# First attention of a fused two-layer kernel: decays folded into scaled copies of q and k, masks for half of the steps

## The chip, the cores and the metric

The kernel runs on the 8 cores of one Trainium2 chip. Each core computes one batch element of 2048 rows by 1024 features, with no exchange between cores. The metric is the device time in microseconds of the slowest core.

## What is computed

A layer is an attention and a feed-forward part, each added to its input behind a layer norm. Layer 0 has an attention whose scores are multiplied by a decay of the distance between query and key, and a linear layer with weights and inputs rounded to fp6 blocks. Layer 1 has a plain attention and a gated network in fp4. Only the first attention matters here (S = 2048, 16 heads of 64):

```python
attn_scores = jnp.einsum('bhqd,bhkd->bhqk', q, k) / jnp.sqrt(jnp.float32(D))
time_diffs = jnp.abs(t[:, None] - t[None, :])
dp = jnp.clip(decay_params, 0.01, 0.9999)
decay_masks = dp[:, :, None, None] ** time_diffs[None, None, :, :]     # two decays per head
mix = jax.nn.softmax(mix_weights, axis=-1)
decay_mask = jnp.einsum('hnqk,hn->hqk', decay_masks, mix)
attn_probs = jax.nn.softmax(attn_scores * decay_mask[None], axis=-1)
out = jnp.einsum('bhqk,bhkd->bhqd', attn_probs, v)
```

A decay to the power of a distance can be split where the query lies in one half of the sequence and the key in the other: dp^(q - k) = dp^(q - 1024) times dp^(1024 - k).

## The kernel before

`heads` is one function for both attentions (`layer` 0 and 1). It writes five instruction streams, one per engine, which meet only through semaphores. Each engine works strictly in the order of its stream.

The preamble of layer 0 (about 0 to 125 us): for each of 16 row tiles, SyncE loads x (`load_x`), VectorE takes the layer-norm statistics (`stats`) and normalises (`normalise`), TensorE transposes (L738), ScalarE copies to `u_fm`, and TensorE makes v (L749). Between the tiles VectorE advances the fp6 rounding of the first feed-forward weight, 8 units of 7 steps in `quant_fp6` (L113 to L144), whose loads and stores stand on GpSimd's queue, and ScalarE and VectorE build a table of decays (`table`, four pieces) that goes to device memory (`gtab`) and comes back per head as the mask source `emask`.

The steady part: 8 head pairs, each with 4 query blocks of 512 and 16 key chunks of 128, so 512 steps g = 64 hp + 16 qb + kc. A block is 16 steps. A step is:

- TensorE, `scores` (L794, L795): two matmuls, one per head, 64 partitions by 128 columns (64*128), side by side in the rows of the array, into `psS[g % 2]`, 128 keys by 2 x 512 queries. It waits until the buffer has been read: in layer 0 by the mask (`mk`), in layer 1 by the exponential (`ex`).
- VectorE, layer 0 only (L618): scores times decays into `msk`. Layer 1 has no mask.
- ScalarE (L719 in layer 0, L724 in layer 1): the exponential into `ebf`.
- TensorE, `weighted` (L805 to L811), three steps later in layer 0 (`LAG`), two in layer 1: two matmuls of 128*64 with v into `pA` and two with ones into `pB`, the sums.

Between them TensorE projects q and k of the next head pair into `pj` (L764, L766, pairs of 128*64 matmuls): `PROJECT_AT` gives the chunks (one pair of matmuls each) of each of the 16 steps, 16 in a block. A group of 8 chunks is copied by ScalarE (`qk_copy`, L663). Once a block ScalarE takes the reciprocal of the sums as exp(-ln) (L708, L712), VectorE multiplies `pA` by it (`weigh`, L591), and GpSimd adds the bias (L438). In layer 1, VectorE makes the copies (L602) and the fp4 rounding.

The order inside TensorE's stream is what the prediction walks through:

```python
for g in range(NSTEP + LAG):
    if g < NSTEP:
        scores(g)
        if g < NSTEP - 64:
            for d, c in (PROJECT_AT, PROJECT_BY_RECIP)[layer][g % 16]:
                qk_project(8 + g // 16 * 2 + d, c)
    if g >= LAG:
        weighted(g - LAG)
```

Of the kernel before, what the change touches and what calls it, by code (L numbers as in the profile page):

```python
# [61 lines left out]
class Common:  # L62


    def __init__(self, nc):
# [251 lines left out]
def build_fused():  # L317
# [56 lines left out]
def heads(nc, dv, pre, layer, cm, dram, x_d, prep, next_qk=()):
# [45 lines left out]
    lnd, rc, at, biased = sem("sums_log"), sem("recip"), sem("attn_weighted"), sem("attn_biased")  # L420
    if layer == 0:
# [9 lines left out]
        em_in = [sem(f"emask_in{i}") for i in range(2)]  # L431

    def gpsimd_heads(g):
        def bias(b):
# [9 lines left out]
        for hp in range(NHP):  # L444
            if hp == 0 and layer == 0:
                g.wait_ge(u_s, 2)
            if hp == 1 and layer == 0:
                prep.sync_units(g, 0, len(prep.units))
            if layer == 0:
                for b in range(max(4 * hp - 12, 0), max(4 * hp - 8, 0)):  # L450
                    bias(b)
            if hp == 2 and layer == 0:
                prep.sync_end(g)
                g.dma_start(out=cm.wo[0][:].rearrange("p (c f) -> p c f", c=NC),
# [1228 lines left out]
```

## Time and profile before

| | us |
|---|---|
| median of 3 runs | 2313.77 (2313.64 to 2314.73) |
| span of the profiled execution, slowest core | 2316.4 (cores from 2294.1) |
| first attention, first mask to last exponential | about 139 to 766 |
| second attention | about 1014 to 1602 |
| busy: TensorE, VectorE, ScalarE, GpSimd | 2043.9, 1881.5, 1583.6, 499.0 |

The profiled execution has no time of its own apart from its span, so the span is set beside the median. Rows give a start in us from the span's start, a length, the engine (PE is TensorE, DVE VectorE, ACT ScalarE, POOL GpSimd), the line, and the tiles by the program's names. "x5" merges five instructions; the length then reaches from the start of the first to the end of the last, or is their sum. What stands in brackets is how long the engine stood idle before, and who released it. The end of a matmul is modelled.

### The profile page before, as it was taken

The numbers are of one execution on the slowest core, as the hardware profiler recorded it, in microseconds if no ns is written. First come the engines' busy times: TensorE is split into PE (matmuls) and PEld (weight loads), VectorE is DVE, ScalarE is ACT, GpSimd is POOL, SyncE is SP. The second block draws the span as 40 slices with busy tenths as digits, with TensorE's granted clock in tenths as the row PEclk, the third lists the DMA queues.
The fourth block names the chain that finished last, engine by engine and source line by source line (L and its number), as shares of the span: only waits on it lengthen the run. The fifth ranks groups of instructions, "written<-read, shape, count | busy, mean of one in ns | idle before, by whom it ended". The sixth has DMA issues, their size and how long they took to land. (4 is left out here: it accounts for less than half of the span.)

```text
span 2316.4 us, 43159 instructions; the slowest of 8 cores (2294.1 to 2316.4 us)
## 1 busy us (share of the span) xinstructions
PE 2043.9 (88%) x12872; PEld 810.8 (35%) x12960; DVE 1881.5 (81%) x2603; ACT 1583.6 (68%) x1980; POOL 499.0 (22%) x374
## 2 busy tenths in 40 slices
PE   4799999999998599989999999998775999999998
PEld 2333333333322244433333333322432444444444
DVE  5759999999999578758888999881766888888886
ACT  3569999999999356559999999996652433333333
POOL 0111011100001333302323232330321222222221
PEclk9999999999999799999999999998987999999999
DMA  8642022112104433114444543325664011011100
GB/s 190 183 60 42 5 45 45 37 10 46 36 13 44 91 92 92 65 54 104 104 115 104 140 117 94 110 72 117 210 203 78 10 37 37 19 37 37 37 20 28
DMA packets 118783, 172.59 MB, mean 75 GB/s; under 512 B 71552, under 2 KB 75648, under 8 KB 118416
## 3 DMA queue, kind: packets, MB, share of 16 engines
q1 hardware_dynamic: 79296, 146.75, 21.7%
q0 software_dynamic: 39264, 23.07, 7.5%
q8 instruction: 114, 1.87, 0.3%
q14 instruction: 109, 0.89, 0.1%
HBM read 135.07 MB, written 43.65 MB: 77 GB/s over the span
## 5 line engine op out<-in xcount | busy, mean ns | idle before, releaser
L618 DVE TENSOR_TENSOR a_msk<-a_psS,a_emask 128x1024 f32<-128x1024 f32 x512 | 589.0, 1217 | 45.5 <-PE a_psS L795 25.9
L719 ACT ACTIVATE a_ebf<-a_msk 128x1024 bf16<-128x1024 f32 x512 | 523.5, 1050 | 31.9 <-DVE a_msk L618 13.5
L724 ACT ACTIVATE a_ebf<-a_psS 128x1024 bf16<-128x1024 f32 x512 | 502.7, 1027 | 29.9 <-PE a_psS L795 13.2
L794 PE MATMUL a_psS<-a_qb,a_kb 64*128 64x512 bf16 x1024 | 394.0, 385 | 53.7 <-DVE a_msk L618 27.7
L805 PE MATMUL a_pA<-a_ebf,c_v_all 128*64 128x512 bf16 x1024 | 397.9, 389 | 17.1 <-ACT a_ebf L719 16.8
L806 PE MATMUL a_pA<-a_ebf,c_v_all 128*64 128x512 bf16 x1024 | 399.3, 390 | 0.0
L795 PE MATMUL a_psS<-a_qb,a_kb 64*128 64x512 bf16 x1024 | 397.4, 388 | 0.0
L811 PE MATMUL a_pB<-a_ebf,c_ones 128*64 128x512 bf16 x1024 | 391.2, 382 | 0.0
L810 PE MATMUL a_pB<-a_ebf,c_ones 128*64 128x512 bf16 x1024 | 390.0, 381 | 0.6 <-ACT a_lsum L708 0.2
L764 PE MATMUL a_pj<-c_u_fm,c_wqk 128*64 128x512 bf16 x960 | 334.1, 396 | 19.7 <-DVE a_kb L602 7.8
L766 PE MATMUL a_pj<-c_u_fm,c_wqk 128*64 128x512 bf16 x960 | 335.9, 398 | 0.0
L794 PEld LDWEIGHTS a_psS<-a_qb,a_kb 64*128 64x128 bf16 x1024 | 94.4, 92 | 479.7 <-issue 479.7
L296 POOL TENSOR_TENSOR p_wqb<-p_q,p_scale 128x1024 bf16<-128x1024 bf16 (+1 forms) x76 | 152.8, 2027 | 421.6 <-DVE p_q L287 421.5
L1496 ACT ACTIVATE f_a<-f_y 128x512 bf16<-128x512 f32 (+1 forms) x128 | 77.2, 604 | 209.0 <-DVE f_y L1429 208.8
L1355 POOL TENSOR_TENSOR f_qb<-f_q,f_bm 128x512 bf16<-128x512 bf16 (+1 forms) x128 | 129.0, 1008 | 387.5 <-DVE f_q L1447 352.7
L1595 PE MATMUL f_pd<-c_wd,f_hqT 128*128 128x512 bf16 x686 | 185.0, 415 | 4.7 <-DVE r_xt L1388 2.4
L1574 PE MATMUL f_pg<-f_wgT,f_xqT 128*128 128x512 bf16 x766 | 175.1, 372 | 2.1 <-ACT f_sg L1504 1.1
L438 POOL TENSOR_SCALAR c_attn<-a_mean,a_bv 128x512 bf16<-128x512 f32 x32 | 50.0, 1564 | 558.0 <-DVE a_mean L591 558.0
L1580 PE MATMUL f_pu<-f_wuT,f_xqT 128*128 128x512 bf16 (+1 forms) x739 | 164.8, 362 | 1.5
L764 PEld LDWEIGHTS a_pj<-c_u_fm,c_wqk 128*64 128x64 bf16 x960 | 91.9, 107 | 189.6 <-issue 177.0
L805 PEld LDWEIGHTS a_pA<-a_ebf,c_v_all 128*64 128x64 bf16 x1024 | 110.6, 108 | 124.4 <-issue 112.7
L810 PEld LDWEIGHTS a_pB<-a_ebf,c_ones 128*64 128x64 bf16 x1024 | 112.3, 110 | 69.7 <-issue 14.1
(165 smaller groups left out, 3398.3 us busy)
## 6 DMA issues: line engine op xcount, KB each, us to landing
a_emask<-a_gtab SPq DMA_DIRECT2D x16, 992.0 KB, 9.2
xs<-r_xt SPq DMA_DIRECT2D x30, 512.0 KB, 4.5
r_xt<-xs SPq DMA_DIRECT2D x30, 512.0 KB, 4.4
p_wch<-f_wd SPq DMA_DIRECT2D x32, 352.0 KB, 4.0
p_wch<-f_wg SPq DMA_DIRECT2D x22, 512.0 KB, 5.1
p_wch<-f_wu SPq DMA_DIRECT2D x22, 512.0 KB, 4.7
r_xt<-x SPq DMA_DIRECT2D x16, 512.0 KB, 5.2
y<-r_xt SPq DMA_DIRECT2D x16, 512.0 KB, 2.9
```

The lines of the kernel that those rows point to most:

```text
L618: v.tensor_tensor(m3, p3, e3, ALU.mult).then_inc(mk, 1)
L719: s.activation(out=ebf[g % NE][:], in_=msk[g % NM][:], func=AF.Exp).then_inc(ex, 1)
L724: s.activation(out=ebf[g % NE][:], in_=psS[g % 2][:], func=AF.Exp, scale=np.float32(0.125)).then_inc(ex, 1)
L764: pe.matmul(pqk(i)[0:64, :], wqk[hp % 2][:, w0:w0 + 64], u, start=(c == 0), stop=(c == NC - 1), tile_position=(0, 0))
L766: inst = pe.matmul(pqk(i)[64:128, :], wqk[hp % 2][:, w0 + 64:w0 + 128], u, start=(c == 0), stop=(c == NC - 1), tile_position=(0, 64))
L794: pe.matmul(psS[g % 2][:, 0:512], k[0:64, ksl], q[0:64, qsl], start=True, stop=True, tile_position=(0, 0))
L795: pe.matmul(psS[g % 2][:, 512:1024], k[64:128, ksl], q[64:128, qsl], start=True, stop=True, tile_position=(64, 0)).then_inc(sc, 1)
L805: pe.matmul(pA[b % 2][0:64, :], v_all[:, vb:vb + 64], e[:, 0:512], start=first, stop=last, tile_position=(0, 0))
L806: pe.matmul(pA[b % 2][64:128, :], v_all[:, vb + 64:vb + 128], e[:, 512:1024], start=first, stop=last, tile_position=(0, 64))
L810: pe.matmul(pB[0:64, :], ones[:, 0:64], e[:, 0:512], start=first, stop=last, tile_position=(0, 0))
L811: pe.matmul(pB[64:128, :], ones[:, 0:64], e[:, 512:1024], start=first, stop=last, tile_position=(0, 64)).then_inc(pvd, 1)
L1595: inst = pe.matmul(pd[:, fs * 512:(fs + 1) * 512], hqT[m % 3][:, ic * 128 - i0:ic * 128 - i0 + 128], wd[:, w0 + fs * 512:w0 + (fs + 1) * 512],
```

## The change

In the first attention only:

- **Near and far steps.** Steps are reordered by `key_chunk`: even g takes a key chunk of the query's own half of the sequence (near), odd g one of the other half (far). Near steps are as before, with a mask. In far steps VectorE does nothing; ScalarE takes the exponential from `psS` directly.
- **Far operands.** GpSimd multiplies each 512 columns of q and k by factors of the two decays (`scale_far`: four instructions of 64x512, bf16 times f16, reversed in the first half), into `far[n][h2]`, where both decays are stacked in 128 partitions; a single buffer. TensorE's far scores are four matmuls of 128*64 in place of two of 64*128.
- **Semaphores.** Near scores wait for the mask of two steps earlier, far scores for the exponential of two steps earlier and, at six steps of a head pair, for the far operands (`fd`).
- **Moved.** The copies of q and k and the reciprocal go from ScalarE to VectorE: a plain copy of the sums (`sums_copy`), the DVE reciprocal in two halves of 256 (`recip`), then `weigh` at step 10. The fp6 rounding goes from the preamble into the blocks (7 steps in each two blocks until it is done), its loads and stores from GpSimd's to SyncE's queue. `woT` is loaded at head pair 5.
- **Tables.** The mask table shrinks from 4095 to 2047 distances (two pieces), per head pair 480 KB instead of 992 KB a head; a second table of factors `ftab` is written and read. The tables are made earlier in the preamble.
- **Projection.** `PROJECT_FIRST` replaces `PROJECT_AT`.
- **Last feed-forward part:** it reuses existing semaphores, with counts carried on.

```diff
+HALF = T // 2
+NG = 2 * HALF - 1
+PROJECT_FIRST = [[], [], [], [(0, c) for c in range(5)], [(0, 5)], [(0, 6)], [(0, 7)], [], []] + \
+    [[(1, c)] for c in range(6)] + [[(1, 6), (1, 7)]]
+FAR = [(1, 2), (0, 0), (1, 3), (0, 1), (1, 0), (0, 2), (1, 1), (0, 3)]
+def key_chunk(layer, g):
+    qb, s = g // 16 % 4, g % 16
+    if layer == 1:
+        return s
+    return 8 * (qb // 2 ^ s % 2) + s // 2
+def near(g):
+    return g % 2 == 0
+def nears(g):
+    return g // 2 + 1
...
     def gpsimd_heads(g):
+        def scale_far(n):
+            hp, (j, ts) = n // 8, FAR[n % 8]
+            g.wait_ge(qe, 8 * hp + GROUPS[0].index((j, ts)) + 1)
+            g.wait_ge(fac_in[hp % 2], 32 * (hp // 2 + 1))
+            if n >= 8:
+                g.wait_ge(biased, n // 2 - 3)
+            if hp:
+                g.wait_ge(sc, 64 * (hp - 1) + (((16, 32, 48, 64)[ts]) if j == 0 else (64, 64, 32, 32)[ts]))
+            for h2 in range(2):
+                for i in range(2):
...
+                    inst = g.tensor_tensor(far[j][h2][i * 64:(i + 1) * 64, ts * 512:(ts + 1) * 512],
+                                           qkb[j][hp % 2][h2 * 64:(h2 + 1) * 64, ts * 512:(ts + 1) * 512],
+                                           bass.AP(f.tensor, f.offset + i * HALF + first, [f.ap[0], [step, 512]]),
+                                           ALU.mult)
+            inst.then_inc(fd, 1)
...
+            for b in range(4 * NHP):
+                hp, qb = b // 4, b % 4
...
+                for n in range(2 * b + 4, min(2 * b + 6, 8 * NHP)):
+                    scale_far(n)
+                if b:
+                    bias(b - 1)
+            bias(4 * NHP - 1)
...
     def sync_heads(sp):
+            for hp in range(2, NHP):
+                prep.sync_units(sp, 2 * hp - 4, 2 * hp - 2)
                 load_emask(sp, hp)
...
     def vector_heads(v):
-                if t >= 4:
-                    advance(units, 4)
+        def sums_copy(b):
+            v.wait_ge(pvd, 16 * (b + 1))
+            v.tensor_scalar(lsum[:], pB[:], 0.0, None, ALU.add).then_inc(lnd, 1)
+        def recip(b, half):
+            v.wait_ge(lnd, b + 1)
+            v.reciprocal(rec[:, half * 256:(half + 1) * 256], lsum[:, half * 256:(half + 1) * 256]).then_inc(rc, 1)
...
+                if not near(g):
+                    continue
+                m = nears(g) - 1
...
                 v.wait_ge(sc, g + 1)
-                if g >= NM:
-                    v.wait_ge(ex, g - NM + 1)
+                if m >= NM:
+                    v.wait_ge(ex, g - 2 * NM + 1)
                 v.tensor_tensor(m3, p3, e3, ALU.mult).then_inc(mk, 1)
-                if kc == 4 and g >= 16:
-                    weigh(g // 16 - 1)
+                if s == 0 and b and 2 * b + 7 < 8 * NHP:
+                    qk_copy(2 * b + 7)
+                if s == 6 and 2 * b + 8 < 8 * NHP:
+                    qk_copy(2 * b + 8)
+                if s == 2 and b:
+                    sums_copy(b - 1)
+                if s in (4, 8) and b:
+                    recip(b - 1, s // 8)
+                if s == 10 and b:
+                    weigh(b - 1)
+                if s == 12:
+                    advance(units, (1, 1)[b % 2])
+                if s == 14:
+                    advance(units, (4, 1)[b % 2])
...
     def scalar_heads(s):
-                s.wait_ge(mk, g + 1)
-                s.activation(out=ebf[g % NE][:], in_=msk[g % NM][:], func=AF.Exp).then_inc(ex, 1)
-                if g % 8 == 7 and g < NSTEP - 64:
-                    qk_copy(g // 8 + 8)
+                if near(g):
+                    s.wait_ge(mk, nears(g))
+                    s.activation(out=ebf[g % NE][:], in_=msk[(nears(g) - 1) % NM][:], func=AF.Exp).then_inc(ex, 1)
+                else:
+                    s.wait_ge(sc, g + 1)
+                    s.activation(out=ebf[g % NE][:], in_=psS[g % 2][:], func=AF.Exp).then_inc(ex, 1)
...
     def tensor_heads(pe):
-        scores_read = mk if layer == 0 else ex
+        far_need = {1: 2, 9: 3, 17: 4, 33: 6, 41: 7, 49: 8}
         def scores(g):
...
-            if g >= 2:
-                pe.wait_ge(scores_read, g - 1)
+            if g >= 2 and layer == 0 and near(g):
+                pe.wait_ge(mk, nears(g - 2))
+            elif g >= 2:
+                pe.wait_ge(ex, g - 1)
+            if layer == 0 and not near(g):
+                if g % 64 in far_need:
+                    pe.wait_ge(fd, 8 * hp + far_need[g % 64])
+                for h2 in range(2):
+                    for i in range(2):
+                        k0 = kc * 128 + i * 64
+                        inst = pe.matmul(psS[g % 2][i * 64:(i + 1) * 64, h2 * 512:(h2 + 1) * 512],
+                                         far[1][h2][:, k0:k0 + 64], far[0][h2][:, qsl], start=True, stop=True,
+                                         tile_position=(0, i * 64))
+                inst.then_inc(sc, 1)
+                return
```

## Rows read from the trace of the kernel before

**Rows 1.** Stretches: length, busy us (instructions) by engine, clock, DMA share, GB/s.
```profile
232.00:290.00 58.00, 53.85 (x380) 17.66 (x380) 55.94 (x51) 54.47 (x60) 4.69 (x3) 1.00 0.04 5
...
696.00:754.00 58.00, 46.32 (x292) 13.29 (x290) 57.33 (x53) 53.60 (x56) 9.17 (x8) 1.00 0.40 40
```

**Rows 2.** Page, costliest groups: busy us, mean ns, idle before and its releaser.
```profile
L618 DVE TENSOR_TENSOR a_msk<-a_psS,a_emask 128x1024 f32<-128x1024 f32 x512 | 589.0, 1217 | 45.5 <-PE a_psS L795 25.9 <-ACT a_ebf L719 19.1
L719 ACT ACTIVATE a_ebf<-a_msk 128x1024 bf16<-128x1024 f32 x512 | 523.5, 1050 | 31.9 <-DVE a_msk L618 13.5
L724 ACT ACTIVATE a_ebf<-a_psS 128x1024 bf16<-128x1024 f32 x512 | 502.7, 1027 | 29.9 <-PE a_psS L795 13.2
```

**Rows 3.** Timeline of DVE, first attention: start, us, instruction, idle before and its releaser.
```profile
165.35 0.68 DVE L591 TENSOR_TENSOR a_mean<-a_pA,a_rec 128x512 f32<-128x512 f32 x1
...
734.51 15.92 DVE L618 TENSOR_TENSOR a_msk<-a_psS,a_emask 128x1024 f32<-128x1024 f32 x14
...
751.79 0.68 DVE L591 TENSOR_TENSOR a_mean<-a_pA,a_rec 128x512 f32<-128x512 f32 x1
...
768.48 0.69 DVE L591 TENSOR_TENSOR a_mean<-a_pA,a_rec 128x512 f32<-128x512 f32 x1 [3.56 <-ACT a_rec L712]
```

**Rows 4.** Timeline of PE, second attention, one step.
```profile
1230.26 0.40 PE L764 MATMUL a_pj<-c_u_fm,c_wqk 128*64 128x512 bf16 x1
...
1230.50 0.38 PE L805 MATMUL a_pA<-a_ebf,c_v_all 128*64 128x512 bf16 x1
...
1230.72 0.38 PE L810 MATMUL a_pB<-a_ebf,c_ones 128*64 128x512 bf16 x1
...
1231.03 0.39 PE L794 MATMUL a_psS<-a_qb,a_kb 64*128 64x512 bf16 x1
...
1231.35 0.40 PE L764 MATMUL a_pj<-c_u_fm,c_wqk 128*64 128x512 bf16 x1
```

**Rows 5.** Timeline of all engines where one released another, first attention.
```profile
138.85 0.39 PE L795 MATMUL a_psS<-a_qb,a_kb 64*128 64x512 bf16 x1
...
139.35 2.36 DVE L618 TENSOR_TENSOR a_msk<-a_psS,a_emask 128x1024 f32<-128x1024 f32 x2 [24.80 <-PE a_psS L795]
...
140.67 1.06 ACT L719 ACTIVATE a_ebf<-a_msk 128x1024 bf16<-128x1024 f32 x1 [0.97 <-DVE a_msk L618]
...
763.88 2.19 ACT L719 ACTIVATE a_ebf<-a_msk 128x1024 bf16<-128x1024 f32 x2
...
766.21 0.38 PE L805 MATMUL a_pA<-a_ebf,c_v_all 128*64 128x512 bf16 x1 [0.51 <-ACT a_ebf L719]
```

**Rows 6.** Timeline of ACT where exponentials follow back to back.
```profile
163.07 3.88 ACT L719 ACTIVATE a_ebf<-a_msk 128x1024 bf16<-128x1024 f32 x4
...
1551.33 14.74 ACT L724 ACTIVATE a_ebf<-a_psS 128x1024 bf16<-128x1024 f32 x16
```

**Rows 7.** Groups by line and shape, DVE and POOL.
```profile
L602 DVE TENSOR_SCALAR a_kb<-a_pj,a_bk 128x512 bf16<-128x512 f32 x31 | 22.9, 740 | 25.4 <-DMA a_bv<-a_bv_pc 15.0 <-PE a_pj L766 10.4
...
L271 DVE RECIPROCAL p_bm<-p_scale 128x64 f32<-128x64 f32 x44 | 21.1, 522 | 0.0
...
L141 DVE TENSOR_TENSOR p_q<-p_wch,p_bm 128x1024 fp8e4<-128x1024 f32 x8 | 9.8, 1224 | 0.6
...
L1355 POOL TENSOR_TENSOR f_qb<-f_q,f_bm 128x512 bf16<-128x512 bf16 x112 | 119.1, 1063 | 359.0 <-DVE f_q L1447 324.2 <-PE f_ptr L1563 34.8
...
L438 POOL TENSOR_SCALAR c_attn<-a_mean,a_bv 128x512 bf16<-128x512 f32 x32 | 50.0, 1564 | 558.0 <-DVE a_mean L591 558.0
```

**Rows 8.** Preamble: PE's waits of 40 to 124 us (total, times, longest), timeline, DMA.
```profile
PE a_pB L738 <- DVE c_attn L564: 15.6, 5, 6.0
PE a_pA L738 <- DVE c_attn L564: 6.1, 3, 2.6
...
107.08 16.35 PE L749 MATMUL a_psS<-c_attn,c_u_fm 128*128 128x512 bf16 x63
...
c_attn<-x SPq DMA_DIRECT2D x8, 512.0 KB, 6.5
```

More of the change, by code:

```diff
@@ L431, in heads @@
         em_in = [sem(f"emask_in{i}") for i in range(2)]
+        fac_in, fd = [sem(f"factors_in{i}") for i in range(2)], sem("far_operands")
     def gpsimd_heads(g):
@@ L443, in gpsimd_heads, with qk_load @@
                         in_=dram["wvT"].ap().rearrange("(c p) f -> p c f", p=128)).then_inc(wv_in, 16)
[L444 to L454, printed above, removed]
-                            in_=dram["woT"].ap().rearrange("(c p) f -> p c f", p=128)).then_inc(cm.wo_in[0], 16)
-            if hp < 2 and layer == 1:
-                continue
-            if layer == 1:
+        def qk_load(hp, n, sources):
+            for j, src in enumerate(sources):
+                g.dma_start(out=wqk[n][:, j * D:(j + 1) * D].rearrange("p (c f) -> p c f", c=NC),
+                            in_=src.ap().rearrange("(c p) f -> p c f", p=128)
+                            [:, :, hp * 128:(hp + 1) * 128]).then_inc(w_in[n], 16)
@@ L575, in vector_heads @@
                 normalise(t)
[L576 removed]
+                if t == 2:
                     decays()
+                if t == 3:
+                    mix()
                 if t == 5:
[L579 to L585 removed]
+                    root()
+                if 6 <= t < 8:
+                    table(t - 6)
         def weigh(b):
[L588 removed]
+            v.wait_ge(rc, (2, 1)[layer] * (b + 1))
             if b:
@@ L674, in table, with factors @@
                              bias=dm[:, 2 + n:3 + n]).then_inc(g_a, 1)
+        def factors():
+            s.wait_ge(mix_v, 8)
+            for n in range(2):
+                s.activation(out=ftab[:, n * HALF:(n + 1) * HALF], in_=dist[:, HALF - 1:NG], func=AF.Exp,
+                             scale=dm[:, n:n + 1], bias=dm[:, 8 + n:9 + n]).then_inc(g_a, 1)
         def v_copy(t):
@@ L1311, in ffn1 @@
     nmr, xs = sem("negative_mean_rstd"), sem("x_normalised")
+    past_in = [len(range(i, NT, 5)) + len(range(i, NT, 4)) for i in range(4)]
+    past_st = [len(range(i, NT, 5)) + len(range(i, NT - 2, 4)) for i in range(4)]
     pieces, at, group = ffn1_order()
```

169 lines of the change are left out of this document (101 added, 68 removed).

## The prediction

> **What bounds the kernel now.** I read three things in this order: busy time by stretch, the timeline of each engine inside the first attention, and the hops between engines there. In a stretch of 58 us in the first attention VectorE is busy 55.94 us, ScalarE 54.47 and TensorE 53.85 [rows 1]. VectorE is the bound: it multiplies each of 512 score tiles by its decays (L618, 1217 ns), and ScalarE takes the exponential of each (L719, 1050 ns) [rows 2]. Back to back, masks start every 15.92/14 = 1.137 us [rows 3]. A block is 16 steps, one query block against all 16 key chunks, and ends in one weighing. From the first weighing (165.35) to the 31st (751.79) there are 30 blocks of 19.55 us, 1.222 us a step [rows 3]. The first mask starts at 139.35 and the last exponential ends at 763.88 + 2.19 = 766.07, so the phase takes 626.7 us [rows 5]. The rest of the run is touched only ahead of 139 us and just behind 766 us.
>
> **What the change takes from each engine in a block.** "Near" steps (even g) keep the mask. "Far" steps (odd g) have none: ScalarE reads their scores directly, and TensorE makes them from q and k copies with both decays stacked, by 4 matmuls of 64 columns instead of 2.
> - VectorE: 8 masks x 1.137 = 9.1; two q/k copies x 0.74 = 1.5; the copy of the sums, a 128x512 read of PSUM like L602, 0.74; weighing 0.69; two reciprocals of 256. A reciprocal of 64 takes 522 ns [rows 7]. In proportion 256 would be 2.09 us; if about 160 ns of the 522 are fixed (my estimate, since the 512-wide ops at about 0.7 us and the 1024-wide at 1.22 leave 0.15 to 0.2 fixed) it is 1.6. I take 1.64, bounds 1.5 and 2.1. Sum 15.3, and 2.2 to 2.6 more in the first 16 blocks for the seven fp6 steps spread over each two blocks (two of them are 1.22 us, L141 [rows 7]). That is under 19.55.
> - ScalarE: back to back, exponentials start every 3.88/4 = 0.97 us from SBUF and 14.74/16 = 0.92 from PSUM [rows 6]: 8 x 0.97 + 8 x 0.92 = 15.1. Its Ln/Exp pairs and copies are gone.
> - TensorE: equal shapes follow each other in 0.22 us a pair (1230.50 to 1230.72), and a change between the 128*64 and the 64*128 form takes 0.31 and 0.32 (1230.72 to 1231.03 to 1231.35) [rows 4]. A step with one projection pair takes 0.24 + 0.22 + 0.31 + 0.32 = 1.09, one without 0.87. A far step costs one pair more (0.22) but shares the shape of what surrounds it, so near plus far is 0.31 + 0.32 + 0.24 + 4 x 0.22 = 1.75, still 0.87 each. 16 x 0.87 + 8 x 2 x 0.218 = 17.5.
> - GpSimd: 8 multiplications of 64x512 and one bias (1.56). Nearest row: 128x512 bf16 x bf16, 1.06 (L1355); the upper bound is 1.56 (the bias reads f32) [rows 7]. 8 x 1.06 + 1.56 + some q/k DMA issues = 10.5, at most 14.6. No operand has a due time nearer than about a block, so all of it is hidden. It would set the pace only at over 2.4 us each.
> - The new waits: on GpSimd the bias waits for the weighing at step 10 with the next two copies queued behind it, which TensorE wants a block later; on SyncE the fp6 loads and stores stand between mask loads that wait for masks and far copies of the head pair before, and a unit is wanted only every two blocks (39 us) and a mask a head pair later. Cost 0 while GpSimd's block (10.5, at most 14.6) stays under the pace.
> By busy time alone the block would thus fall from 19.55 to 17.5.
>
> **The loop that no busy time shows.** There are two score buffers: near uses psS0, far psS1. TensorE works in order. In `scores`, far step g-1 waits until the exponential of far step g-3 has freed psS1. Only behind it, its projection and the A and B matmuls of an older step can near step g be issued. Near g then needs its scores, its mask and its exponential, and far g+1's exponential stands behind that on ScalarE. From the end of exponential g-3 to that of g+1 (four steps):
> - ScalarE end to TensorE start: 763.88 + 2.19 = 766.07 to 766.21 = 0.14 [rows 5]
> - far scores (two pairs) 0.44, A 0.22, B to near scores 0.31: 0.97 [rows 4]
> - near scores start to mask start: 138.85 to 139.35 = 0.50 [rows 5]
> - mask 1.215, its end (140.57) to ScalarE start (140.67) 0.10 [rows 5]
> - two exponentials: 0.97 to the second's start, and 1.03 (L724) for it: 2.00 [rows 2, 6]
> The sum is 4.93 per four steps, 1.23 a step, against 1.09 and less for any engine alone. Every projection pair between a far and the next near score adds 0.218. Two such loops alternate (far steps 1, 5, 9, 13 and 3, 7, 11, 15), and ScalarE's order ties them, so the slower one sets the pace. `PROJECT_FIRST` puts 5 chunks on step 3, 0 on 7, 1 on 11 and 2 on 15: 8 x 0.218 = 1.74 (the other loop has 3). A block with projections is 4 x 4.925 + 1.74 = 21.44, the last four 19.7. **Phase:** 28 x 21.44 + 4 x 19.7 = 679.1 against 626.7: **+52.4**. VectorE's extras mostly fit into the 4.93/2 - 1.14 = 1.3 us between masks; a reciprocal (1.64) exceeds it by 0.3, mostly on the loop that has slack. In the present kernel this loop doesn't exist: scores wait for the mask, not for the exponential.
>
> VectorE's two-input fp6 multiplications now run beside GpSimd's copies. Nearest row: L141, 1.22 us, while GpSimd computes nothing [rows 7]. I take +4 over the 8 odd blocks that have them; if each of the 16 waited out one GpSimd op (1.06), it would be up to 17. The Trainium skill (SBUF — State Buffer, Who interferes with whom) says that a VectorE op with two SBUF inputs and a GpSimd op that reads SBUF exclude each other for a whole instruction, and that masks, with one input in PSUM, don't; no row of before shows such a pair held, and by the rule the upper end would hold where GpSimd is never idle.
>
> **Ahead of the phase.** fp6 units, their loads and stores leave the preamble. Between 40 and 124 us TensorE stands 15.6 + 6.1 = 21.7 us for the normalised rows from VectorE [rows 8], which is busy with fp6 in those gaps. It also runs slow behind such waits: 63 matmuls take 16.35 us where the 0.218 of a pair of half-width ones would make 13.7 [rows 4, 8]; I take 5 us for two such stretches. x is next: tiles land in 6.5 us [rows 8] over four buffers, so one can come every 1.6 us, under the 16 x 0.218 = 3.5 us and some transposes that TensorE takes a tile; what is late next is TensorE itself. **-26**, bounds -15 and -30. The tables shrink, and the extra `ftab` round trip ends before the phase starts; if not, it eats some of the same 26. Head 0's first far operands (two copies of four ops, 8.5 us behind the first projection) fit in the 13.8 us of projections (124.9 to 138.85).
>
> **Behind it.** From the last A matmul (766.21) to the last weighing (768.48) 2.27 us pass [rows 3, 5]. Now: 0.5 to the copy, 0.74, 2 x 1.64 and hops 0.3 = 4.8: **+2.6**. The later phases keep their code (shared semaphores only).
>
> **Sum:** 2316.4 + 52.4 + 4 - 26 + 2.6 = 2349.4 by the profiled execution. Its span is 2.6 us over the median of the runs (2313.77), so 2347. A change under 0.2% (4.6 us) can't be told from none.
>
> **Clock.** TensorE will be busy about 17.5 of 21.4 us. In the stretch of 696 to 754 us it is busy 46.32 of 58 with the granted clock at 1.00 (2.4 GHz) [rows 1], so I charge nothing.
>
> **Rivals.**
> 1. *TensorE becomes the bound* (the loop is shorter than my sum or overlaps): 28 x 17.5 + 4 x 15.1 (ScalarE) = 550, -77 instead of +52.4: 2218. For it: the second attention does run at TensorE's 1.09 and 0.87 [rows 4] with scores that wait for exponentials. Against: no mask stands in that loop. Chance 0.11.
> 2. *Break-even*: the hops overlap by 0.3 us of 4.93 (reads begun before the writer's recorded end), -38 over 128 rounds: 2309, range 2295 to 2318. Chance 0.13.
> 3. *VectorE sets the pace*: a reciprocal of 2.1 us and held fp6 ops. Mask, reciprocal, mask then exceed the loop's half by 0.8 twice a block, and the path goes over to the other loop: about +0.8 a block x 32, plus 13 for held ops: 2386. It decides once an extra op passes 1.3 us by more than the faster loop's slack (1.1). Chance 0.15.
> 4. *GpSimd sets the pace*: the reversed f16 operand or 64 partitions make its op 2.7 us: 8 x 2.7 + 2 = 23.6 a block, 2.2 more x 32: 2417. Only the 1.06 and 1.56 rows bear on it, both against. Chance 0.05.
> The forecast itself has 0.56 (2324 to 2371, loop +-0.15 us and preamble +-8).
>
> The range: 2297 to 2392 leaves out rivals 1 and 4 (0.16). Faster by over 0.2% (under 2309): rival 1 and half of rival 2, 0.18. Within: 0.07. Slower: 0.75.
>
> **What would show it.** Right: first mask near 113 us; weighings 21.4 us apart to the 28th and 19.7 then; masks about 2.5 us apart with VectorE's idle ended by TensorE; ScalarE idle about 0.4 us a pair ended by the mask; far scores waiting for the exponential. Wrong: weighings at 17.5 (rival 1); no idle on VectorE (3); far scores waiting for GpSimd (4); a first mask later than 124 (preamble).

## The result, and the profile after

The median went from 2313.77 to 2368.49 us (five runs each), a ratio of 1.0225 (95% interval 1.0207 to 1.0244): slower, 21 us above the predicted 2347 and inside the range of 2297 to 2392. The profiled execution spans 2361.6 us. Some executions of the kernels are disturbed on one die and take some per cent longer, and the comparisons leave them out; of e8 there are no others, so it is read on the cores of its other die.

The page of the kernel after, costliest groups (columns as in [rows 2], with the masks of L618 now at L701 and the exponentials at L826, near, and L829, far):

```profile
L701 DVE TENSOR_TENSOR a_msk<-a_psS,a_emask 128x1024 f32<-128x1024 f32 x256 | 311.3, 1216 | 203.7 <-PE a_psS L917 158.5
...
L826 ACT ACTIVATE a_ebf<-a_msk 128x1024 bf16<-128x1024 f32 x256 | 270.5, 1057 | 197.4 <-DVE a_msk L701 197.4
...
L911 PE MATMUL a_psS<-a_qfar,a_kfar 128*64 128x512 bf16 x1024 | 158.5, 384 | 117.4 <-ACT a_ebf L829 105.4
...
L829 ACT ACTIVATE a_ebf<-a_psS 128x1024 bf16<-128x1024 f32 x256 | 257.4, 1005 | 0.3 <-PE a_psS L911 0.3
...
L496 POOL TENSOR_TENSOR a_kfar<-a_kb,a_fac 64x512 bf16<-64x512 bf16 x128 | 151.3, 1182 | 109.4 <-ACT a_kb L761 77.2
```

VectorE's masks took 589.0 us and now take 311.3, and the idle time ahead of them went from 45.5 to 203.7 us, most of it ended by TensorE's near scores (158.5, of which 34.0 lie ahead of the first mask). ScalarE idles 197.4 us for the masks, TensorE 105.4 for the far exponentials. Each of the three waits for the next: no engine is full. The stretch that answers to the first of [rows 1]:

```profile
232.00:290.00 58.00, 48.06 (x376) 19.46 (x376) 48.02 (x45) 40.55 (x42) 24.06 (x19) 1.00 0.05 15
```

VectorE went from 55.94 busy us of 58 to 48.02, ScalarE from 54.47 to 40.55, TensorE from 53.85 to 48.06. Over the whole phase VectorE's busy time fell from 604.9 to 528.5 us and ScalarE's from 586.1 to 504.1, while TensorE's rose a little, from 571.5 to 579.2. So two engines got less work and none got much more, and yet the phase became longer: what grew is waiting.

The timeline of VectorE after, first mask and some of the 32 weighings, against [rows 3, 5]:

```profile
113.44 1.23 DVE L701 TENSOR_TENSOR a_msk<-a_psS,a_emask 128x1024 f32<-128x1024 f32 x1 [34.04 <-PE a_psS L917]
...
152.72 0.68 DVE L660 TENSOR_TENSOR a_mean<-a_pA,a_lsum 128x512 f32<-128x512 f32 x1
...
485.88 0.68 DVE L660 TENSOR_TENSOR a_mean<-a_pA,a_lsum 128x512 f32<-128x512 f32 x1
...
724.79 0.68 DVE L660 TENSOR_TENSOR a_mean<-a_pA,a_lsum 128x512 f32<-128x512 f32 x1
...
787.44 0.68 DVE L660 TENSOR_TENSOR a_mean<-a_pA,a_lsum 128x512 f32<-128x512 f32 x1
...
808.13 0.68 DVE L660 TENSOR_TENSOR a_mean<-a_pA,a_lsum 128x512 f32<-128x512 f32 x1
...
820.48 0.69 DVE L660 TENSOR_TENSOR a_mean<-a_pA,a_lsum 128x512 f32<-128x512 f32 x1 [0.17 <-DVE a_lsum L672]
```

- The first mask starts 25.9 us earlier (139.35 before), the last weighing 52.0 later (768.48 before).
- Blocks with fp6 steps: (485.88 - 152.72) / 15 = 22.21 us, in turns 21.79 and 22.64. Blocks with projections behind them: (724.79 - 485.88) / 11 = 21.72. Last head pair: 20.69. Before, a block took 19.55 on average up to the 31st weighing (19.5 to 19.8, and 19.0 in the last head pair).
- The last far exponential ends at 814.26 + 1.01 = 815.27, so the phase takes 701.8 us where it took 626.7: +75.1. The tail behind it is 5.21 (2.41 before): +2.8. -25.9 + 75.1 + 2.8 = +52.0.
- The rest lies behind the phase. The spans differ by 45.2, since the second attention starts 48.8 later instead of 52.0 and the end takes 3.6 less, on another core with a mean clock of 0.967 instead of 0.959. The medians differ by 54.7. I read stage times from the profiles and totals from the runs.

One round of the loop, from the timelines of TensorE, VectorE and ScalarE after:

```profile
547.96 0.62 PE L911 MATMUL a_psS<-a_qfar,a_kfar 128*64 128x512 bf16 x4 [0.81 <-ACT a_ebf L829]
...
549.16 0.39 PE L916 MATMUL a_psS<-a_qb,a_kb 64*128 64x512 bf16 x1
...
549.73 1.23 DVE L701 TENSOR_TENSOR a_msk<-a_psS,a_emask 128x1024 f32<-128x1024 f32 x1
...
551.05 1.06 ACT L826 ACTIVATE a_ebf<-a_msk 128x1024 bf16<-128x1024 f32 x1 [0.98 <-DVE a_msk L701]
...
552.01 1.01 ACT L829 ACTIVATE a_ebf<-a_psS 128x1024 bf16<-128x1024 f32 x1
...
553.16 0.62 PE L911 MATMUL a_psS<-a_qfar,a_kfar 128*64 128x512 bf16 x4 [0.59 <-ACT a_ebf L829]
```

Far scores to near scores 1.20 us (one projection pair in it), to the mask 0.57, to the near exponential 1.32, to the far one 0.96, its length 1.01, to the next far scores 0.14: 5.20, or 4.98 without the pair.

There are two such loops, as the prediction says: one runs over far steps 1, 5, 9 and 13 (this round is of that one), the other over 3, 7, 11 and 15. The two reciprocals stand on VectorE right ahead of the masks of steps 6 and 10, so they lie in the first loop, and eight of the changed kernel's eleven chunks on odd steps lie in the second. That one of the two reciprocals holds its mask can be seen: the near scores at 543.39 were masked only at 544.59, 1.20 us later, where it is 0.57 otherwise.

### The profile page after: what moved, and what is told of

It is laid out like the page before. It is cut to its first block and busy times, and to the rows that moved or that the text cites. A ratio compares the mean times of both kernels' runs of the same rounds, so it can differ in the third digit from the quotient of the medians.

```text
span 2361.6 us, 44162 instructions; the slowest of 8 cores (2345.9 to 2361.6 us)
## 1 busy us (share of the span) xinstructions
PE 2045.6 (87%) x13472; PEld 854.8 (36%) x13472; DVE 1774.7 (75%) x2499; ACT 1497.1 (63%) x1858; POOL 789.1 (33%) x614
## 3 DMA queue, kind: packets, MB, share of 16 engines
q1 hardware_dynamic: 82912, 148.72, 20.7%
## 5 line engine op out<-in xcount | busy, mean ns | idle before, releaser
L832 ACT ACTIVATE a_ebf<-a_psS 128x1024 bf16<-128x1024 f32 x512 | 503.0, 1027 | 29.6 <-PE a_psS L917 12.2
L701 DVE TENSOR_TENSOR a_msk<-a_psS,a_emask 128x1024 f32<-128x1024 f32 x256 | 311.3, 1216 | 203.7 <-PE a_psS L917 158.5
L826 ACT ACTIVATE a_ebf<-a_msk 128x1024 bf16<-128x1024 f32 x256 | 270.5, 1057 | 197.4 <-DVE a_msk L701 197.4
L873 PE MATMUL a_pj<-c_u_fm,c_wqk 128*64 128x512 bf16 x960 | 326.6, 393 | 12.3 <-DVE a_kb L681 8.4
L875 PE MATMUL a_pj<-c_u_fm,c_wqk 128*64 128x512 bf16 x960 | 327.1, 393 | 0.0
L916 PE MATMUL a_psS<-a_qb,a_kb 64*128 64x512 bf16 x768 | 297.1, 387 | 25.4 <-ACT a_ebf L832 22.7
L917 PE MATMUL a_psS<-a_qb,a_kb 64*128 64x512 bf16 x768 | 298.2, 388 | 0.0
L911 PE MATMUL a_psS<-a_qfar,a_kfar 128*64 128x512 bf16 x1024 | 158.5, 384 | 117.4 <-ACT a_ebf L829 105.4
L829 ACT ACTIVATE a_ebf<-a_psS 128x1024 bf16<-128x1024 f32 x256 | 257.4, 1005 | 0.3 <-PE a_psS L911 0.3
L916 PEld LDWEIGHTS a_psS<-a_qb,a_kb 64*128 64x128 bf16 x768 | 70.9, 92 | 344.6 <-issue 344.6
L496 POOL TENSOR_TENSOR a_kfar<-a_kb,a_fac 64x512 bf16<-64x512 bf16 x128 | 151.3, 1182 | 109.4 <-ACT a_kb L761 77.2
L1698 PE MATMUL f_pg<-f_wgT,f_xqT 128*128 128x512 bf16 (+1 forms) x768 | 176.1, 374 | 2.0 <-ACT f_sg L1628 1.1
L873 PEld LDWEIGHTS a_pj<-c_u_fm,c_wqk 128*64 128x64 bf16 x960 | 101.5, 108 | 161.4 <-issue 124.0
```

Source lines behind the costliest of these rows:

```text
L701: v.tensor_tensor(m3, p3, e3, ALU.mult).then_inc(mk, 1)
L832: s.activation(out=ebf[g % NE][:], in_=psS[g % 2][:], func=AF.Exp, scale=np.float32(0.125)).then_inc(ex, 1)
L873: pe.matmul(pqk(i)[0:64, :], wqk[hp % 2][:, w0:w0 + 64], u, start=(c == 0), stop=(c == NC - 1), tile_position=(0, 0))
L875: inst = pe.matmul(pqk(i)[64:128, :], wqk[hp % 2][:, w0 + 64:w0 + 128], u, start=(c == 0), stop=(c == NC - 1), tile_position=(0, 64))
L916: pe.matmul(psS[g % 2][:, 0:512], k[0:64, ksl], q[0:64, qsl], start=True, stop=True, tile_position=(0, 0))
L917: pe.matmul(psS[g % 2][:, 512:1024], k[64:128, ksl], q[64:128, qsl], start=True, stop=True, tile_position=(64, 0)).then_inc(sc, 1)
```

## The experiments

All start from the kernel after, and "us less" or "more" is against its median of 2368.49 unless said otherwise. The kernel before was run beside them; its median was 2313.9 to 2315.2. e2, e3, e4 and e7 have a single run each. The comparable runs of the kernel after lie between 2363.2 and 2368.5, so a difference of theirs is good to some 5 us, and the block lengths say more than the totals.

**e1: near scores of step g + 1 ahead of the far scores of step g.** If the loop is the cause, one swap in TensorE's order opens it; the semaphore counts of the readers follow.

```diff
             if g < NSTEP:
-                scores(g)
+                if layer == 1 or g == 0:
+                    scores(g)
+                elif g % 2:
+                    if g + 1 < NSTEP:
+                        scores(g + 1)
+                    scores(g)
...
-                v.wait_ge(sc, g + 1)
+                v.wait_ge(sc, max(g, 1))
...
-                    s.wait_ge(sc, g + 1)
+                    s.wait_ge(sc, min(g + 2, NSTEP))
```

> The changed kernel with one thing altered: in TensorE's stream the near scores of step g+1 are issued ahead of the far scores of step g (the counts of the score semaphore follow). Same instructions, same operands, same result. Theory (the four-step loop: near scores stand behind a far score that waits for the exponential): the loop is gone, VectorE can mask while ScalarE is in the exponential ahead. What remains is TensorE at 17.5 us a block and VectorE at 8 x 1.14 + 2 x 0.74 + 2 x 0.68 + 2 x 1.7 = 15.4, 18.5 to 19 with the fp6 steps. Weighings then lie 18.5 to 19.5 us apart in the first 16 blocks and 17.5 to 18.3 behind them, instead of 22.2 and 21.7; the phase falls from about 702 us to 575 to 600, the kernel to 2240 to 2270. Rival (TensorE itself: doubled far matmuls, changes of tile form): weighings stay at 21.7, within 10 us of the changed kernel. Rival (VectorE held by GpSimd or by the reciprocals): the quiet blocks behind the fp6 steps get to 20 at best, kernel about 2320.

Measured: 2255.56 us, ratio to before 0.9729 (0.9708 to 0.9750): 113 us less than the changed kernel, and faster than the kernel before. Its busy times from 300 to 700 us, some groups there, and ScalarE's timeline:

```profile
300.00:700.00 400.00, 373.87 (x3032) 159.01 (x3030) 349.51 (x322) 347.36 (x351) 228.39 (x193) 1.00 0.23 39
```
```profile
L833 ACT ACTIVATE a_ebf<-a_psS 128x1024 bf16<-128x1024 f32 x176 | 180.3, 1024 | 34.9 <-PE a_psS L915 32.6
...
L915 PE MATMUL a_psS<-a_qfar,a_kfar 128*64 128x512 bf16 x700 | 109.0, 391 | 0.6 <-ACT a_ebf L833 0.5
```
```profile
543.16 1.02 ACT L833 ACTIVATE a_ebf<-a_psS 128x1024 bf16<-128x1024 f32 x1 [0.20 <-PE a_psS L915]
...
548.14 1.02 ACT L833 ACTIVATE a_ebf<-a_psS 128x1024 bf16<-128x1024 f32 x1 [1.06 <-PE a_psS L915]
```

Far scores no longer wait for ScalarE (0.5 us in 400, against 105.4 in the phase before the swap). Blocks fall to 18.34 and 19.25 in turns with fp6, 18.34 behind, and 17.18 in the last head pair. TensorE is busy 93% of the stretch. The same work in the same instructions, in another order, gives this: opening the loop gives back twice what the change lost. What is left of ScalarE's idling is 0.20 us a pair of steps, ended by TensorE's far scores, and one gap of 1.06 behind the five chunks of step 3.

**e2: projection chunks on even steps only**, where they stand behind the near scores and so outside the loop; TensorE's order otherwise as in the kernel after.

```diff
-PROJECT_FIRST = [[], [], [], [(0, c) for c in range(5)], [(0, 5)], [(0, 6)], [(0, 7)], [], []] + \
-    [[(1, c)] for c in range(6)] + [[(1, 6), (1, 7)]]
+PROJECT_FIRST = [[(0, c) for c in cs] for cs in ((), (), (0, 1), (), (2, 3, 4), (), (5, 6, 7), ())] + \
+    [[(1, c) for c in cs] for cs in ((0, 1), (), (2, 3), (), (4, 5), (), (6, 7), ())]
```

> The changed kernel with the 16 projection chunks of a block moved to even steps (3 and 2 a step), where they stand between near and far scores and no longer between a far score and the next near one. Theory (loop): the 8 x 0.218 = 1.74 us of chunks on the slower loop go; what is left is the block without projections that the last head pair already shows, 20.7 us. Weighings 20.7 to 21 behind the fp6 steps (21.7 now), 21.2 to 21.7 with them (22.2 now); kernel 20 to 30 us faster than the changed one. Rival (TensorE's total work sets the pace): nothing moves, the work is the same.

Measured: 2324.97 us, -43.5 against the kernel after. The timeline of VectorE:

```profile
168.58 0.68 DVE L660 TENSOR_TENSOR a_mean<-a_pA,a_lsum 128x512 f32<-128x512 f32 x1
189.26 0.68 DVE L660 TENSOR_TENSOR a_mean<-a_pA,a_lsum 128x512 f32<-128x512 f32 x1
...
666.70 0.68 DVE L660 TENSOR_TENSOR a_mean<-a_pA,a_lsum 128x512 f32<-128x512 f32 x1
687.38 0.68 DVE L660 TENSOR_TENSOR a_mean<-a_pA,a_lsum 128x512 f32<-128x512 f32 x1
```

Nearly every block takes 20.7 to 20.8 us, what the last head pair takes with no projection at all. Sixteen pairs of matmuls, 3.5 us of TensorE, cost nothing on the right side of the near scores. That is more than I expected (20 to 30 us): the blocks with fp6 steps, for which I had 21.2 to 21.7, take 20.7 too. There L117, one of the short fp6 steps that e4 is about, takes 170 ns and not 1094.

**e7: the same chunks on odd steps only**, in threes and twos, inside the loop.

```diff
+PROJECT_FIRST = [[(0, c) for c in cs] for cs in ((), (0, 1, 2), (), (3, 4, 5), (), (6, 7), (), ())] + \
+    [[(1, c) for c in cs] for cs in ((), (0, 1), (), (2, 3), (), (4, 5), (), (6, 7))]
```

> The changed kernel with its projection chunks on odd steps only, in threes and twos (steps 1, 3, 5, 9, 11, 13, 15), where they stand between the far scores and the near scores behind them. Theory (those matmuls are part of the loop, what stands on even steps is not): with all on even steps a block took 20.74, the same as the last head pair without any; here up to 16 times 0.218 = 3.5 us are added, less where another link (a reciprocal of 1.74 us ahead of a mask) is late anyway: a block 22.8 to 24.2, time 2385 to 2425. Rival, only the sum of TensorE's work counts, or VectorE's reciprocals set the pace: the block stays at 20.7 to 21.8, time 2325 to 2365.

Measured: 2395.89 us, 71 above e2 with the same instructions. The timeline of VectorE, blocks without fp6:

```profile
707.52 0.68 DVE L660 TENSOR_TENSOR a_mean<-a_pA,a_lsum 128x512 f32<-128x512 f32 x1
730.14 0.68 DVE L660 TENSOR_TENSOR a_mean<-a_pA,a_lsum 128x512 f32<-128x512 f32 x1
752.57 0.68 DVE L660 TENSOR_TENSOR a_mean<-a_pA,a_lsum 128x512 f32<-128x512 f32 x1
```

22.62 and 22.43, a little under the range I gave, +1.8 over e2 instead of up to +3.5. The prediction's own rule fits better than that expectation: two loops alternate and the slower sets the pace. Steps 1, 5, 9 and 13 hold 3 + 2 + 2 + 2 = 9 chunks, and 9 x 0.218 = 1.96 on top of the 20.7 of e2, which has the reciprocals in that same loop, is 22.7. In the blocks with fp6 it was 22.6 to 24.8.

**e3: reciprocals cut to 16 columns of 256**, to price VectorE's long op between masks. Most of the sums are left uninverted, so this part of the softmax is missing.

```diff
-            v.reciprocal(rec[:, half * 256:(half + 1) * 256], lsum[:, half * 256:(half + 1) * 256]).then_inc(rc, 1)
+            v.reciprocal(rec[:, half * 256:half * 256 + 16], lsum[:, half * 256:half * 256 + 16]).then_inc(rc, 1)
```

> The changed kernel with VectorE's two reciprocals a block over 16 columns each instead of 256 (most of the sums are left as they are, so the attention's rows are not divided). Takes 2 x 1.5 us a block off VectorE. Theory (loop, with a reciprocal that exceeds the 1.3 us between masks by 0.4): the blocks without projections fall from 20.7 to the loop's 19.7, those with them from 21.7 to 21.4, with fp6 from 22.2 to about 21.9; kernel 10 to 15 us faster. Rival (VectorE sets the pace): 3 us a block less, kernel about 95 us faster.

Measured: 2351.59 us, -16.9. In the blocks with projections but no fp6 it changed nothing (21.79 and 21.58 in turns, 21.79 and 21.60 with the reciprocals); in the last head pair it did, by the timeline of VectorE:

```profile
758.51 0.68 DVE L660 TENSOR_TENSOR a_mean<-a_pA,a_lsum 128x512 f32<-128x512 f32 x1
778.68 0.68 DVE L660 TENSOR_TENSOR a_mean<-a_pA,a_lsum 128x512 f32<-128x512 f32 x1
798.76 0.68 DVE L660 TENSOR_TENSOR a_mean<-a_pA,a_lsum 128x512 f32<-128x512 f32 x1
```

20.17 and 20.08 instead of 20.7. So the bare loop is 20.1 / 4 = 5.03 us a round. The reciprocals add 0.6 to the loop of steps 1, 5, 9 and 13, and the chunks 0.218 each to the loop that they stand in. The slower loop sets the block, and this gives all the blocks without fp6: 20.1 + 8 x 0.218 = 21.8 for the kernel after (21.7 measured, and 20.7 + 3 x 0.218 = 21.4 in the other loop, so the reciprocals don't show), 20.7 for e2 and the last head pair (20.7), 20.7 + 9 x 0.218 = 22.7 for e7 (22.5). In the blocks with fp6 the reciprocals do matter: 21.79 and 22.09 in turns instead of 21.79 and 22.64, 4.1 us of the 12.4 by which the last weighing is earlier. Another 3.0 come off the tail (9.35 us from the 31st to the 32nd weighing, 12.35 with them).

**e4: far operands of 16 columns instead of 512 from the second head pair on**, to price GpSimd. The far scores then rest on operands that mostly are not rewritten.

```diff
+                    w = 512 if hp == 0 else 16
-                    inst = g.tensor_tensor(far[j][h2][i * 64:(i + 1) * 64, ts * 512:(ts + 1) * 512],
-                                           qkb[j][hp % 2][h2 * 64:(h2 + 1) * 64, ts * 512:(ts + 1) * 512],
-                                           bass.AP(f.tensor, f.offset + i * HALF + first, [f.ap[0], [step, 512]]),
+                    inst = g.tensor_tensor(far[j][h2][i * 64:(i + 1) * 64, ts * 512:ts * 512 + w],
+                                           qkb[j][hp % 2][h2 * 64:(h2 + 1) * 64, ts * 512:ts * 512 + w],
+                                           bass.AP(f.tensor, f.offset + i * HALF + first, [f.ap[0], [step, w]]),
```

> The changed kernel with GpSimd's far multiplications over 16 columns instead of 512 from the second head pair on (far scores are computed from stale operands). Takes GpSimd off the shared port. Theory: only the fp6 steps feel it; the small VectorE operation of 0.18 us that now takes 1.09 falls back to 0.18, blocks with fp6 go from 22.2 to about 21.7, the others stay at 21.7 and 20.7; kernel 6 to 10 us faster. Rival (GpSimd sets the pace through late far operands): every block gets shorter, the kernel by 50 us and more.

Measured: 2353.36 us, -15.1, more than the 6 to 10 expected. Of the full blocks only those with fp6 became shorter (21.78 and 21.60, where they were 21.79 and 22.64). Of the 11.7 us by which the last weighing is earlier (808.74), 7.3 are theirs. 4.2 lie ahead of the first weighing, and most of those are not GpSimd's: the first mask stands 1.8 earlier, and 1.4 us come from TensorE's clock (under "The start" below). GpSimd doesn't set the pace; it holds some fp6 steps of VectorE. The instructions on the fp6 scales (durations min/median/max), after:

```profile
L117 DVE TENSOR_SCALAR p_bm<-p_bm x8: 1086/1094/1171, 135.2 to 446.7; 128x32 f32<-128x32 f32 x8
...
L136 DVE TENSOR_SCALAR p_bm<-p_bm x8: 643/644/646, 136.9 to 448.3; 128x32 f32<-128x32 f32 x8
...
L141 DVE TENSOR_TENSOR p_q<-p_wch,p_bm x8: 1215/1215/1217, 155.0 to 466.3; 128x1024 fp8e4<-128x1024 f32 x8
```

and in e4:

```profile
L117 DVE TENSOR_SCALAR p_bm<-p_bm x8: 170/170/266, 131.9 to 436.2; 128x32 f32<-128x32 f32 x8
...
L136 DVE TENSOR_SCALAR p_bm<-p_bm x8: 180/181/643, 132.7 to 436.9; 128x32 f32<-128x32 f32 x8
```

**e8: the fp6 rounding back in the preamble**, all else as in the kernel after; its loads and stores on GpSimd's queue again, four steps a row tile from the fifth on.

```diff
             qk_load(1, 1, own_qk)
+            prep.sync_units(g, 0, len(prep.units))
...
-                prep.sync_units(sp, 2 * hp - 4, 2 * hp - 2)
...
                 normalise(t)
...
+                if t >= 4:
+                    advance(units, 4)
+            for _ in units:
+                pass
...
-                if s == 12:
-                    advance(units, (1, 1)[b % 2])
-                if s == 14:
-                    advance(units, (4, 1)[b % 2])
```

> The changed kernel with the fp6 rounding put back into the preamble (four steps a row tile from the fifth on, loads and stores on GpSimd's queue), all else as changed. Theory: the move of the fp6 steps was worth most of the 26 us by which the first mask came earlier (113.44 against 139.35), and cost about 0.45 us in each of 16 blocks: first mask at 131 to 139, blocks all 21.6 to 21.8, so +20 to +26 and -7: 2378 to 2390. Rival, the preamble is set by TensorE and the x tiles and the shorter tables made the gain: first mask at 113 to 120, time 2355 to 2366.

Measured: there is no median that can be compared (it was 2491.61). Cores 4 to 7 span 2368.7 to 2375.9, where the same four take 2346.0 to 2361.6 in the kernel after. The timeline of VectorE, core 6:

```profile
140.95 1.23 DVE L705 TENSOR_TENSOR a_msk<-a_psS,a_emask 128x1024 f32<-128x1024 f32 x1 [21.15 <-PE a_psS L915]
...
179.68 0.68 DVE L665 TENSOR_TENSOR a_mean<-a_pA,a_lsum 128x512 f32<-128x512 f32 x1
...
201.47 0.68 DVE L665 TENSOR_TENSOR a_mean<-a_pA,a_lsum 128x512 f32<-128x512 f32 x1
```

On cores 4 to 7 the first mask starts at 135.07 to 140.95. In the kernel before it is 138.42 to 139.35 on the same cores, in the kernel after 112.44 to 113.44. So nearly the whole gain of the preamble is the fp6 work with its loads and stores; a gain from the shorter tables can't be told from the spread. The blocks are 21.79 and 21.60 throughout, so the move costs 16 x 0.5 = 8 us in the phase.

**e5: e1 and e2 together.** The diffs are theirs.

> Both edits together: near scores of step g+1 issued ahead of the far scores of step g, and the 16 projection chunks of a block on even steps only. Theory (the loop far exponential, far scores, chunk, near scores, mask, two exponentials; once it is opened, ScalarE's two exponentials of 1.02 and 1.05 us with a gap of 0.20 set 2.17 a pair): in the first reordering the only long gap of ScalarE in a block was 1.06 us at the far scores behind the five chunks of step 3, so a block falls by about 1 us, from 18.34 to 17.3 to 17.6, over 28 blocks some 22 to 28 us: about 2230 (2222 to 2240). Rival, VectorE sets the pace of the reordered kernel (8 masks, 2 copies, 2 reciprocals, sums and weighing are about 16.2 us a block with waits between): the chunks' place changes nothing, blocks stay at 18.3, time 2252 to 2258. Rival, the copies of q and k come too late for the near scores that are issued a step earlier: over 2260.

Measured: 2249.13 us, ratio to before 0.9725 (0.9707 to 0.9742). The intervals of e1 and e5 overlap, and the blocks only fall from 18.34 to 18.1 (18.21 and 19.16 with fp6), not to 17.3 to 17.6. The rival on VectorE came nearer, but its time (2252 to 2258) was not met either. VectorE's timeline, and ScalarE's beside it:

```profile
544.60 1.16 DVE L705 TENSOR_TENSOR a_msk<-a_psS,a_emask 128x1024 f32<-128x1024 f32 x1
545.73 0.75 DVE L685 TENSOR_SCALAR a_qb<-a_pj,a_bq 128x512 bf16<-128x512 f32 x1
546.48 1.23 DVE L705 TENSOR_TENSOR a_msk<-a_psS,a_emask 128x1024 f32<-128x1024 f32 x1
547.62 1.74 DVE L676 RECIPROCAL a_lsum<-a_lsum 128x256 f32<-128x256 f32 x1
549.28 1.16 DVE L705 TENSOR_TENSOR a_msk<-a_psS,a_emask 128x1024 f32<-128x1024 f32 x1
```
```profile
545.86 1.06 ACT L830 ACTIVATE a_ebf<-a_msk 128x1024 bf16<-128x1024 f32 x1 [0.33 <-DVE a_msk L705]
...
550.53 1.06 ACT L830 ACTIVATE a_ebf<-a_msk 128x1024 bf16<-128x1024 f32 x1 [0.38 <-DVE a_msk L705]
```

The gap of 1.06 at step 3 is gone. In its place VectorE works without a pause from the first reciprocal to the mask behind the second, and ScalarE waits for both masks. That is so around the reciprocals only. The busy times of 500 to 600 us (columns as in [rows 1]), and two near scores that follow each other away from them, by TensorE's timeline:

```profile
500.00:600.00 100.00, 97.89 (x800) 42.55 (x796) 84.95 (x79) 89.00 (x89) 60.21 (x51) 1.00 0.12 28
```
```profile
552.75 0.39 PE L920 MATMUL a_psS<-a_qb,a_kb 64*128 64x512 bf16 x1
...
554.92 0.39 PE L920 MATMUL a_psS<-a_qb,a_kb 64*128 64x512 bf16 x1
```

They stand 2.17 us apart with TensorE at work all the time between, which is the prediction's 2 x 0.87 + 2 x 0.218 = 2.18 for a pair of steps with two chunks. Eight such pairs would be 17.4 of the 18.07 us, and the pairs at the reciprocals take 2.44 to 2.50. So in blocks with projections TensorE sets most of the pace now, and VectorE's reciprocals add about 0.7 us.

**e9: e5 with the fp6 steps spread**, 2 + 2 and 1 + 2 of them in two blocks in place of 1 + 4 and 1 + 1.

```diff
                 if s == 12:
-                    advance(units, (1, 1)[b % 2])
+                    advance(units, (2, 1)[b % 2])
                 if s == 14:
-                    advance(units, (4, 1)[b % 2])
+                    advance(units, (2, 2)[b % 2])
```

> Near scores first, chunks on even steps, and the seven fp6 steps of two blocks as 2 + 2 and 1 + 2 in place of 1 + 4 and 1 + 1. Theory (in the reordered kernel VectorE sets the pace of the 8 fp6 blocks that took 19.16 against 18.21 beside them; even block 15.5 + 3.5 = 19.0 by durations): the sum of the two blocks is what counts, and it falls only by what was not full, from 37.4 to 36.6 to 37.2, over 8 pairs 2 to 6 us: 2243 to 2248. Rival, GpSimd's multiplications hold the small fp6 operations whatever their place: no change, 2248 to 2252.

Measured: 2259.09 us, ratio 0.9758 (0.9722 to 0.9794). Both expectations are off: it isn't faster than e5 but by the medians 10 us slower, though the intervals overlap. Two fp6 blocks took 19.44 + 19.08 = 38.5 us, against 18.21 + 19.16 = 37.4 in e5, and 8 pairs of blocks make 9 us of it. Short steps, core 1 of e9:

```profile
L136 DVE TENSOR_SCALAR p_bm<-p_bm x8: 781/924/931, 129.6 to 399.3; 128x32 f32<-128x32 f32 x8
L138 DVE TENSOR_SCALAR p_bm<-p_bm x8: 569/570/594, 145.1 to 414.9; 128x32 f32<-128x32 f32 x8
```

On core 1 of e5 they are 649 and 168 ns (medians), while L117 went the other way, from 882 to 617. Where a short step falls beside GpSimd's multiplications decides what it takes. Together the three take 0.41 us more in two blocks, of the 1.1 that were measured; what the rest is, no run shows.

## Why the prediction came out as it did

The direction and the cause are right: the loop of far exponential, far scores, near scores, mask and two exponentials, which no busy time shows, turned less work for VectorE and ScalarE into more time. e1 opens it and takes 113 us away; e2 and e7 move work out of it and into it. The size was too small: the profile's phase grew by 75.1 us and not by 56.4 (52.4 and 4).

1. **Loop of 4.925 us.** Mis-sized. e3 shows 5.03, the rows above 4.98. They give where: near scores to mask took 0.57 us (546.21 to 546.78 and 549.16 to 549.73 alike) and not the 0.50 of the phase's first mask [rows 5]; the other links add up to 4.41 as forecast to 0.02. About 0.03 more is that one round in four of e3's last head pair takes 5.10, where the others take 4.99. 32 blocks x 4 x 0.105 = +13.
2. **Projection, 8 x 0.218 = 1.74 a block.** Right as a rule (the slower of two loops: e2, e3 and e7), a bit high beside the rest: a block behind the fp6 ones takes 21.7 where 20.1 + 1.74 is 21.84. 28 blocks x -0.12 = -3.
3. **"VectorE's extras mostly fit."** Right for 28 blocks, wrong for the last four: there the reciprocals show, 0.6 a block: +2.4. The prediction had them "mostly on the loop that has slack", and with no chunks in either loop there is no slack. The reciprocal itself was 1.74 us (1.64 taken).
4. **fp6 beside GpSimd, +4.** Named the wrong operations. The two-input multiplications stayed at 1.215 us. What became longer are the short one-input steps on the scales: L117 took 182 ns in the kernel before and 1094 now, L136 181 and 644. They stand in a run of four at step 14 of every second block, and the mask waits behind them: 22.64 instead of 21.6 to 21.8. 8 such blocks make 8 us, +4 over the term. e4, with GpSimd's ops small, takes all of it back; e3, with the reciprocals small, about half, so it needs both.
5. **The start.** Not in the sum. From the first mask to the first weighing 26 steps took 39.28 us, 1.51 each, where 22.2 / 16 = 1.39 is the pace: +3. TensorE came to the far scores of step 3 from 1.67 us of idling and ran slowly over them and the five chunks behind, by its timeline after:

```profile
116.88 1.07 PE L911 MATMUL a_psS<-a_qfar,a_kfar 128*64 128x512 bf16 x4 [1.67 <-ACT a_ebf L829]
117.70 0.63 PE L873 MATMUL a_pj<-c_u_fm,c_wqk 128*64 128x512 bf16 x1
...
120.30 0.39 PE L916 MATMUL a_psS<-a_qb,a_kb 64*128 64x512 bf16 x1
```

   1.07 us for four far matmuls that took 0.62 at step 1 and take 0.62 later, and 0.63 for a matmul of a chunk where it is 0.38 elsewhere: the granted clock was 1.00 from 112 to 116 us and 0.50, the lower of its two levels (1.2 GHz), from 117 to 119. In e4's profile it was 1.00 there, and the third mask came 6.07 us behind the first instead of 7.43: so the clock is 1.4 of the 3. Another 1.0 is the first run of fp6 steps, of which half is in the pace already; the rest is not resolved.
6. **Preamble -26, tail +2.6.** Right: -25.9 and +2.8. e8 confirms the reason for the first, and so does the trace: from 40 to 113 us TensorE waits 1.3 us for VectorE's rows (21.7 before, from 40 to 124), and from 40 to 110 us it is busy 67.25 of 70 us at a granted clock of 1.00, where it was 61.49 of 84 (40 to 124 us) at 0.90. The tail's two reciprocals are 3.36 us of its 5.21.
7. **GpSimd hidden at 1.06 us an op.** It took 1.18 and was hidden (e4).

13 - 3 + 2.4 + 4 + 3 = 19.4, of the 75.1 - 56.4 = 18.7 by which the phase was under-forecast. Of the "what would show it" list the first mask (113.44) came as told, and so did each named wait in kind. Their size did not: ScalarE idled 197.4 / 256 = 0.77 us a pair for the mask and not 0.4. The weighings came 21.7 to 22.2 apart, not 21.4, and 20.7 at the end, not 19.7, with masks 2.7 apart and not 2.5.

The rivals: TensorE as the bound (17.5 a block) is not the case in the kernel after, since e2 has the same matmuls in 20.7. It appears once the loop is opened: in e5 17.4 of 18.07 us are TensorE's. The 17.18 of e5's last head pair, without projections, are not (16 x 0.87 = 13.9); there ScalarE is the busiest (41.57 of 45 us). Break-even by overlapped hops is refuted, the hops were longer. VectorE setting the pace is not the case in the kernel after (e3 took 16.9 us off and not 95), though its mechanism, a held fp6 step ahead of a mask, is term 4.

What stretched near scores to mask from 0.50 to 0.57 is open. It is not a difference between the kernels: in the kernel after, too, the first two near scores reach their mask in 0.50 and 0.49 us (112.94 to 113.44, 114.82 to 115.31), and of the 151 later ones for which VectorE idled 150 take 0.56 or 0.57. The row that the prediction took was the first of its kind, and so not a typical one.

## What to carry to other kernels

Before work is taken off the busiest engine, walk the waits of one round in the order in which each engine issues: two streams that share an in-order engine (here near and far tiles on TensorE) can close a loop through all engines that is longer than any engine's work. The remedy is the order of issue, not less work: scores of the next mask ahead of scores that wait for an exponential, and filler matmuls behind what another engine is waiting for. Here filler cost nearly its full length in the slower of two such loops (1.8 us for nine chunks of 0.218) and nothing outside them. And take the price of a hop from the steady part of a trace, not from the first occurrence.

## What was unexpected of the hardware

A VectorE operation on 128x32 values, one input and 182 ns long while GpSimd was idle, took 1094 ns (median of 8) while GpSimd multiplied 64x512 bf16 from SBUF, and 170 ns again where those multiplications were cut to 16 columns. The wait was also paid the other way round. GpSimd's and VectorE's timelines after:

```profile
158.04 5.74 POOL L496 TENSOR_TENSOR a_kfar<-a_kb,a_fac 64x512 bf16<-64x512 bf16 x4 [2.82 <-PE a_psS L911]
163.85 4.78 POOL L496 TENSOR_TENSOR a_qfar<-a_qb,a_fac 64x512 bf16<-64x512 bf16 x4
```
```profile
157.93 1.22 DVE L144 TENSOR_TENSOR p_wqb<-p_q,p_bm 128x1024 bf16<-128x1024 fp8e4 x1
```

Here four GpSimd multiplications that start 0.1 us behind VectorE's two-input one take 0.96 us longer than the four behind them, nearly the 1.11 that were left of it: who came first kept the other out. The Trainium skill (SBUF — State Buffer, Who interferes with whom) says both: that a tensor_scalar can enter a mode with which it contends with GpSimd, and that whoever issues first gets the shared pair for the whole instruction. The trace agrees with the second, and with the first for L117, L136 and, in e9, L138; masks with their input in PSUM stayed at 1.22 us.
